# Products of the identity ahead of three waits at the start, and a new order of the last attention round

### Which function is being tuned?

```python
x = x + attention_0(layernorm(x), w_project, w_out)        # x: 4 x 512 x 256; 16 heads of 16, causal
x = x + mixture_0(layernorm(x), router_w, router_b, expert_w, expert_b)   # 8 experts, top 2 per output
x = x + attention_1(layernorm(x), w_qkv, w_proj)           # 16 heads of 128, 4 key/value heads;
                                                           # attends over the 4 batch entries of a position
x = x + mlp_1(layernorm(x), gate, up, down)                # 256 -> 2048 -> 256, fp4 weights with block scales
...
def attention_1(x, w_qkv, w_proj):
    q, k, v = split(x @ w_qkv.T)                            # 4 groups of (4 q + k + v) x 128
    p = softmax(q @ k.T / sqrt(128))                        # 4 x 4 for each position and head
    return (p @ v) @ w_proj.T
```

### What does the change do?

At the start of layer 0 TensorE runs 105, then 24, then 70 extra products of the 128x128 bf16 identity with itself. They go into bank 4, and nothing reads them. The first 105 stand ahead of the transposes, the 24 between the transposes and the query/key products, the 70 behind those and ahead of the row-maximum products. In the last attention round of layer 1, block 1's outputs go to banks 0 to 3, block 2's outputs wait for the low parts of block 0 instead of block 1, and the two gate/up tiles stand behind the outputs of blocks 2 and 3 instead of 0 and 1; they now wait until block 1's low parts are out of banks 0 to 3.

```diff
--- before.py
+++ after.py
@@ -371,6 +371,7 @@
 
         MAXB, STB, PVB = (0, 1, 7), (2, 4), 6
         NB0 = len(MAXB)
+        FIRST_ROWS, FIRST_PARTS, FIRST_STACKS = 105, 24, 70
         BATCH_WORK = sum(map(len, bank_work(False, False)))
         TOP0 = 14
         LATE = [("den", NG - 1), ("back", 0), ("back", 1), ("proj", 0), ("proj", 1)]
@@ -751,8 +752,17 @@
                         mm = pe.transpose(out(P, P * q), o_raw[:, P * q:P * (q + 1)], ident[:, :])
                     return mm
 
+                def keep_clocked(count):
+
+                    for _ in range(count):
+                        pe.matmul(bank(STB[1], P), identb[:, :], identb[:, :], start=True, stop=True, skip_group_check=True)
+
+                keep_clocked(FIRST_ROWS)
                 for n, (kind, arg) in enumerate(START):
+                    if n == len(PREPARE):
+                        keep_clocked(FIRST_STACKS)
                     if n == KC:
+                        keep_clocked(FIRST_PARTS)
                         pe.wait_ge(wsplit_hi, 1)
                         pe.wait_ge(wsplit_lo, 1)
                     if n == len(PREPARE):
@@ -1665,8 +1675,9 @@
 
             return a[:, :, :].rearrange("p h (b t) -> p (h b) t", b=B)[:, :, T8 * j + 8 * o:T8 * j + 8 * (o + 1)]
 
-        def o_bank(o):
-            return bank(4 + o).rearrange("p (n q) -> p n q", q=8)
+        def o_bank(g, j, o):
+
+            return bank(o if (g, j) == (G - 1, 1) else 4 + o).rearrange("p (n q) -> p n q", q=8)
 
         def all_rounds(round_):
             for g in range(G):
@@ -1795,12 +1806,16 @@
                     n = NB * g + j
                     pe.wait_ge(s_vev, NB * g + NB)
                     pe.wait_ge(s_smb, SMB * n + SMB)
+                    last, first_bank = g == G - 1, 4
+                    if last and j == 1:
+                        first_bank = 0
+                        pe.wait_ge(s_sma, SMA * (NB * (G - 1) + NB - 1) + TURNED)
                     for k in range(KV):
                         for o in range(OC):
-                            if j and k == 0:
-                                pe.wait_ge(s_olo, OC * (n - 1) + o + 1)
+                            if j and k == 0 and not (last and j == 1):
+                                pe.wait_ge(s_olo, OC * (n - (2 if last and j == 2 else 1)) + o + 1)
                             rows = slice(T8 * o, T8 * (o + 1))
-                            mm = pe.matmul(bank(4 + o, P, P * k), v[rows, j, k, :], pT[j % 2][rows, P * k:P * (k + 1)],
+                            mm = pe.matmul(bank(first_bank + o, P, P * k), v[rows, j, k, :], pT[j % 2][rows, P * k:P * (k + 1)],
                                            start=True, stop=True, skip_group_check=True)
                             if k == KV - 1:
                                 mm.then_inc(s_pv, 1)
@@ -1818,7 +1833,7 @@
 
                 def next_gate_up(m):
 
-                    pe.wait_ge(s_sma, SMA * (NB * (G - 1) + NB - 1) + TURNED)
+                    pe.wait_ge(s_olo, OC * (NB * (G - 1) + 1) + OC)
                     pe.wait_ge(dq.lo, 2)
                     for k, name in enumerate(("gate", "up")):
                         three(bank(2 * m + k), [lambda c: glob[f"{name}_hi"][:, c, P * m:P * (m + 1)],
@@ -1837,8 +1852,8 @@
                             queries_keys(g + 1, chunk(c))
                         if c < NB:
                             outputs(g, c)
-                        if last and c < 2:
-                            next_gate_up(c)
+                        if last and c in (2, 3):
+                            next_gate_up(c - 2)
                     project(g, (0,))
                     if not last:
                         scores(g + 1)
@@ -1880,7 +1895,7 @@
                     n = NB * g + j
                     for o in range(OC):
                         act.wait_ge(s_pv, OC * n + o + 1)
-                        act.activation(o_tile(oT_hi, j, o), o_bank(o), ACT.Copy).then_inc(s_ohi, 1)
+                        act.activation(o_tile(oT_hi, j, o), o_bank(g, j, o), ACT.Copy).then_inc(s_ohi, 1)
 
                 act.sem_inc(s_xhi, 2)
                 act.sem_inc(s_qkhi, NM)
@@ -1968,7 +1983,7 @@
                     n = NB * g + j
                     for o in range(OC):
                         dve.wait_ge(s_ohi, OC * n + o + 1)
-                        dve.tensor_tensor(o_tile(oT_lo, j, o), o_bank(o), o_tile(oT_hi, j, o), ALU.subtract).then_inc(s_olo, 1)
+                        dve.tensor_tensor(o_tile(oT_lo, j, o), o_bank(g, j, o), o_tile(oT_hi, j, o), ALU.subtract).then_inc(s_olo, 1)
                         yield
 
                 def queries_keys_low(g):
```

### What does the profiler show before the change?

The page is one execution under the profiler, slowest core; times in us unless marked ns, Lnnn a source line. Parts: engine busy times, 40 slices in busy tenths (PEclk is TensorE's granted clock), DMA queues, the critical chain, the costliest instruction groups (busy, mean ns, idle before and its releaser), DMA issues. The chain is left out here.

```text
span 1109.5 us, 19918 instructions
## 1 busy us (share of the span) xinstructions
PE 979.0 (88%) x6885; PEld 582.5 (53%) x6960; DVE 831.2 (75%) x1560; ACT 506.2 (46%) x996; POOL 285.8 (26%) x324
## 2 busy tenths in 40 slices
PE   3798989887989878798698999999978999999997
PEld 1445545443546444354244574756765555656554
DVE  4777776763789989899998957857645767777765
ACT  2154445444485575764654415244212444444443
POOL 3244343552512231313351403113155200000000
PEclk9699999998989989799899999999979999999999
DMA  7522222200101001010000101001011000000000
GB/s 205 101 78 80 75 78 76 78 1 2 48 1 48 1 1 48 0 39 9 1 1 20 40 2 25 16 10 31 11 49 39 1 1 20 1 19 0 20 1 19
DMA packets 37087, 35.87 MB, mean 32 GB/s; under 512 B 8584, under 2 KB 33416, under 8 KB 37008
## 3 DMA queue, kind: packets, MB, share of 16 engines
q1 hardware_dynamic: 36048, 34.05, 10.8%
q10 hardware_dynamic: 960, 0.79, 0.5%
HBM read 27.28 MB, written 6.29 MB: 30 GB/s over the span
## 5 line engine op out<-in xcount | busy, mean ns | idle before, releaser
L933 DVE TENSOR_REDUCE bm<-ps 128x4 f32<-128x512 f32 x160 | 102.3, 684 | 30.2 <-PE ps L653 28.5
L832 ACT ACTIVATE pt<-ps 128x1024 f32<-128x1024 f32 (+1 forms) x96 | 82.0, 881 | 70.2 <-PE ps L729 69.5
L2238 ACT ACTIVATE g<-ps 128x512 f32<-128x512 f32 x64 | 38.2, 596 | 134.4 <-PE ps L2185 107.5
L2288 DVE SCALAR_TENSOR_TENSOR g<-g,ps 128x512 f32<-128x512 f32 x64 | 44.0, 687 | 54.6 <-ACT g L2238 54.4
L596 POOL TENSOR_SCALAR_AFFINE_SELECT pt<-pt 128x256 f32<-128x256 f32 (+1 forms) x96 | 48.2, 508 | 117.2 <-ACT pt L832 116.7
L649 PE MATMUL ps<-ks,qs 96*128 96x512 bf16 (+3 forms) x256 | 68.5, 323 | 9.8 <-DMA ks<-scratch_k 5.4
L1734 PE MATMUL ps<-wp_hi,oT_hi 128*128 128x256 bf16 x256 | 71.2, 278 | 5.4 <-DVE oT_lo L1971 5.4
L2201 PE MATMUL ps<-ew_hi,it_hi 128*128 128x256 bf16 x256 | 69.8, 273 | 6.0 <-DVE it_lo L2304 6.0
L179 POOL TENSOR_TENSOR mag_w<-stage 128x512 f32<-128x512 fp8e4 x24 | 26.4, 1100 | 175.1 <-DVE stage L166 175.1
L1734 PE MATMUL ps<-wp_hi,oT_lo 128*128 128x256 bf16 x256 | 71.1, 278 | 0.0
L1734 PE MATMUL ps<-wp_lo,oT_hi 128*128 128x256 bf16 x256 | 71.1, 278 | 0.0
(11 more groups left out here) (309 smaller groups left out, 2735.6 us busy)
## 6 DMA issues: line engine op xcount, KB each, us to landing
qs<-scratch_q SPq DMA_DIRECT2D x64, 64.0 KB, 2.6
ks<-scratch_k SPq DMA_DIRECT2D x52, 64.0 KB, 2.6
q_next<-in_w_qkv SPq DMA_DIRECT2D x4, 768.0 KB, 4.7
X<-in_x SPq DMA_DIRECT2D x4, 512.0 KB, 6.8
w_next<-in_router_w SPq DMA_DIRECT2D x4, 512.0 KB, 4.0
w_next<-in_expert_w SPq DMA_DIRECT2D x4, 512.0 KB, 4.9
p_next<-in_w_proj SPq DMA_DIRECT2D x4, 512.0 KB, 5.6
out<-X SPq DMA_DIRECT2D x8, 256.0 KB, 2.3
```

Source lines behind the costliest of these rows:

```text
L832: act.activation(pt[kt][:, heads[0]:heads[-1] + 1, :], src, ACT.Exp).then_inc(s_exp, 1)
L933: ins = dve.tensor_reduce(bm[:, 2 * g + i // 5, 4 * (i % 5):4 * (i % 5) + 4], src.rearrange("p (k q) -> p k q", k=4), AX_X, ALU.max)
```

### What were the times without the change?

| what | value |
|---|---|
| time, median of 3 | 1110.91 us (1110.61 to 1111.32) |
| the profiled execution: its time, its span | 1111.21 us, 1109.5 us |
| TensorE busy | 979.0 us, 88% |
| VectorE busy | 831.2 us, 75% |
| ScalarE, GpSimd busy | 506.2 us (46%), 285.8 us (26%) |
| mean granted TensorE clock | 0.951 |
| GpSimd writes the last constant that TensorE awaits | 2.72 us, for 0.29 us |

### What happened to the run time?

Change in run time: -0.34%.

The kernel after takes 1106.49 us (median of 6 runs, 1105.25 to 1108.42); the kernel before took 1111.06 us in 6 runs timed beside it. The ratio is 0.9966 with a 95% interval of 0.9955 to 0.9976, so the change makes it faster by 3.8 us, between 2.7 and 5.0. The two medians lie 4.6 us apart, inside that interval; gains are given by the ratios here.

The account below looks back on a forecast made before the run. Both touched stretches were taken as bound by a chain of waits ending at TensorE, not by its throughput. From 1110.9 us, 2.0 at the entry and 2.0 in the last round were subtracted: 1106.9 us, range 1104.2 to 1109.8.

Parts of the forecast that it names:

- Last round, a gain of 2.0 us: Layer 1's last attention round: a gate/up tile fills TensorE's 2.80 us wait ahead of the projection, saving 2.0 us.
- both outcomes: Last round's projection: 3.0 us saved with a full clock; nearly nothing if the clock is still low at 815 us.
- the step on the banks: Last round: VectorE's sequence still ends near 817.5 us, so moving block 1 to other banks removes no time by itself.
- Entry, a gain of 2.0 us: Layer 0's start: 105 unit products bring TensorE's fast rate before 11 us, for a gain of 2.0 us.
- the step through the DMAs: Layer 0's entry: scratch stores and stacked data leave earlier; busy DMA queues keep some of the gain, 2.0 us taken.
- TensorE did as forecast: Layer 0's entry: the 105 end near 11 us, transposes shrink by about 0.9 us, query/key products by about 2.0 us.
- the row maxima gain nothing from a full clock: Layer 0's entry: row maxima at full clock add nothing, as VectorE paces them.
- the MLP just shifts: After the last attention round: the MLP behind the block's end just shifts, with no gain of its own.
- The strongest way to slower: Entry: clock rises late, 105 products delay the transposes by 3.2 us, last tile slow too: about 1113.5 us; slower overall 0.05.

### Why was the prediction right, and where two of its steps were not?

The prediction was 1106.9 us, 2.0 us gained at the entry and 2.0 in the last round of layer 1's attention. Measured are 1106.49 us. The sum is right, its two terms are not: the last round gives about 2 us more than forecast and the entry none that is shown. That the two errors cancel is luck.

**Main cause.** TensorE now computes an MLP tile in the wait ahead of the last round's projection and arrives there at the full clock. Before, the projection ran its first 5.9 us at the half clock (28 products of 256 columns, one per 0.21 us instead of 0.11), a loss of about 3 us; after, it runs none of it so. With the new round alone, without the 199 extra products of the identity (unit products), the kernel took 1106.92 us, ratio 0.9965 (0.9953 to 0.9977), the whole gain. With the new round but that tile left out, the projection fell back to half rate for 5.0 us and the kernel took 1109.71 us, ratio 0.9995 (0.9982 to 1.0008): no gain, for less work.

**Last round, a gain of 2.0 us: mis-sized.** It measured 3.9 us by time, with the new round alone (2.6 to 5.2). In the profiles the new round takes 46.99 and 47.01 us, and the old one 50.07, 50.03, 49.74 and 48.86 in four: 1.9 to 3.1 us less. The prediction named both outcomes, 3.0 us if the clock is full and next to nothing if the tile meets the half clock, and took a middle between them; in both profiles of the new round the clock was full. What would have told them apart is the step on the banks: "moving block 1 to other banks removes no time by itself". VectorE's sequence is indeed the same length to 0.2 us. But block 1's outputs in banks of their own follow block 0's at once, TensorE then idles for 4.48 us, and the slow stretch comes at about 801 to 811 us, under VectorE's work, so that the clock is 1.00 again when the second tile starts at 812.22. With only the second tile moved, and block 1's banks and the first tile left where they were, the half clock lasted until about 818 us, the tile took 4.6 us instead of 2.6 and the gain was 1.5 us (ratio 0.9986, 0.9978 to 0.9995). Which of the two things left in place, the banks or the first tile, keeps the slow stretch late isn't separated.

**Entry, a gain of 2.0 us: the step through the DMAs failed.** TensorE did as forecast: the 105 unit products ahead of the transposes ended just as the input came (the transposes began at 11.53 us, the input was normalised at 11.45), the transposes took 0.9 us less, the query/key products 1.9 us less. "The scratch stores leave earlier, and so does the stacked data" holds only in its first half. The stores left 1.7 us earlier, but the first store took 4.3 us to land instead of 2.6, and the first stack load, which waited 1.9 us for it, went out at 20.60 us (20.41 before); then one load took 1.49 us to issue instead of 0.4, beside a fetch of instructions. The row maxima began 15.9 us after the transposes, against 15.5 before and 15.85 to 15.98 in three more kernels without unit products. With the input's later loads moved away, the stores landed in 1.7 us and the stack loads began 1.5 us earlier with unit products than without, and one SyncE issue of 2.03 us, again beside a fetch, took it back. The unit products alone gave 0.9990 (0.9980 to 1.0001), and the whole change is no faster than its last round alone (0.9966 and 0.9965): at the entry a gain of up to about 2 us can't be excluded, and none is shown.

**That the row maxima gain nothing from a full clock, and the MLP just shifts:** the first half wasn't tested. After the change the maxima still began at the half clock (0.50 from 26 to 32 us), behind 4.04 us without work; with the unit products alone, behind 4.16 us, they ran at full rate, but for 1 us only, from 27.33 us. The MLP did shift, and took 266.0 us in both.

**The strongest way to slower,** all 105 products at the slow rate and 3.2 us of delay, didn't come: the 105 took 8.62 us, and at most 0.1 us of it lay behind the arrival of the input.

**What the unit products cost, which the prediction left out:** 0.7 us of the round's gain was given back in the profile at SyncE's weight loads at the end of the attention, one of which took 1.07 us to issue instead of 0.36, beside a fetch of instructions. In all three profiles with unit products a fetch meets these loads (the long issue is 1.07, 0.77 and 1.33 us), in none of the five without them. With the new round alone that profile's span was 1104.5 us, with the unit products too 1105.5; the timings, 1106.92 and 1106.49 us, don't tell the two apart.

**What stays open:** the time at which the last round starts differs by 2.0 us between profiles of kernels that are the same up to there (797.46, 796.61, 796.53, 795.49), so profiles alone can't settle a microsecond at the entry. And no run moved a fetch of instructions by itself.

### What carries over to other kernels?

Fill the wait that stands directly ahead of a long dense stretch of TensorE, and ask what the clock will be when the filler itself starts: real work put there at the half clock pays back only part (1.5 us here, against 3.9). Where a slow stretch can't be avoided, order the work so that it falls under another engine's chain. Ahead of a stage whose input goes through DMAs, follow the gain through the landing and the issues before counting it; a queue that is already full keeps it. And count the instructions that a filler adds: they moved the fetches of instructions here, and one that meets a DMA issue on the chain costs up to 1.6 us here.

### What did the runs show of the hardware?

- The clock record doesn't show the slow start of TensorE. In the kernel before, the granted clock stands at 1.00 from 13 to 18 us, while products of 512 columns take 0.43 us each until 17.94, the rate that they have at 0.50 elsewhere. In the kernel after, 19, 22 and 25 unit products are under way in the 2 us windows at 3, 5 and 7 us and 40 in the one at 9 us, all under a record of 1.00. The spacing of the products is the thing to read there.
- After a wait of 3.49 us ahead of the projection the granted clock read 0.50, though it had come back to 1.00 just before the wait; with the tile in the wait and 0.79 us of it left, it read 1.00.
- Where the slow stretches lie differs between executions: in four profiles with the old last round, the projection's slow part was 5.9, 5.9, 5.2 and 3.4 us, and the round took 50.07, 50.03, 49.74 and 48.86 us. The Trainium skill, "TensorE: Matmul & The Clock Gate", section "Part 1: The HAM clock gate", says of the start of a kernel that the number of slow matmuls varies from run to run; these traces agree: the same 105 unit products at the start took 8.62 us in one profile and 8.23 in another, and the last round shows such a difference in the middle of a kernel too.
- The long DMA issues of SyncE go with fetches of instructions. In the eight profiles, 111 of the 112 SyncE issues that take 0.9 us or more behind the first 16 us (the median is 0.42) overlap a fetch of instructions. With unit products, some 400 more instructions on TensorE, queue 8 carries 49 packets instead of 47, and one of them falls at 21.9 to 22.2 us, where in all three profiles one SyncE issue took 1.5 to 2.0 us instead of 0.4. The Trainium skill, "Runtime: NRT & Kernel Launch", section "Instruction fetch mechanics", says that a sequencer fetches its instructions in blocks of 16 KiB over a DMA queue, and that the cost of crossing into the next block is mostly hidden. The profile agrees with the block (0.02 MB in one packet); TensorE shows no gap there, so for it the cost is hidden, and the long issue beside it is SyncE's.
